# Second layer and last stage in one block, the last stage in eight halves of two batches

**Profile.** How to read it: one execution, slowest core, us unless ns; L and a number is a source line. 1 busy time by engine, 2 the same in 40 slices (tenths; PEclk the granted TensorE clock), 3 DMA queues, 4 the chain that set the end, 5 groups by cost and what they waited for, 6 DMA issues and landing times. The chain is left out here.

```text
span 1319.0 us, 29905 instructions
## 1 busy us (share of the span) xinstructions
PE 1211.2 (92%) x10914; PEld 995.7 (75%) x10914; DVE 923.5 (70%) x1835; ACT 829.3 (63%) x2519; POOL 551.2 (42%) x543
## 2 busy tenths in 40 slices
PE   4789999999998689999999999999999999997666
PEld 3667888788777578888888888888888888885444
DVE  4788988988987467766767676667667666664333
ACT  3688888988876367565665655655656556553332
POOL 4355664654634056333333333334333343332333
PEclk8999999999999989999999999999999999998899
DMA  3330000000000000000000000000000000000111
GB/s 107 134 160 14 18 14 12 16 12 13 2 21 2 0 25 1 10 1 1 10 2 1 9 1 1 10 1 1 9 2 9 1 2 1 1 2 1 44 52 46
DMA packets 18512, 25.40 MB, mean 19 GB/s; under 512 B 1360, under 2 KB 16976, under 8 KB 17872
## 3 DMA queue, kind: packets, MB, share of 16 engines
q1 hardware_dynamic: 18384, 23.69, 5.4%
HBM read 21.58 MB, written 2.10 MB: 18 GB/s over the span
## 5 line engine op out<-in xcount | busy, mean ns | idle before, releaser
L1214 POOL TENSOR_TENSOR prob<-prob,l_z_inv 128x512 f32<-128x512 f32 x256 | 261.3, 1042 | 439.7 <-DVE l_z_inv L1473 439.7
L1386 ACT ACTIVATE prob<-psum,l_neg_max 128x256 f32<-128x256 f32 x512 | 236.0, 473 | 226.9 <-DVE l_neg_max L1467 226.9
L754 ACT ACTIVATE ring_e<-ring_e,neg_max 128x128 f32<-128x128 f32 x512 | 164.2, 407 | 14.5 <-DVE neg_max L923 14.4
L1467 DVE TENSOR_REDUCE l_neg_max<-psum 128x2 f32<-128x512 f32 x256 | 163.9, 681 | 10.1 <-PE psum L1281 10.1
L1293 PEld LDWEIGHTS psum<-ident,prob 128*128 128x128 f32 x1024 | 109.8, 141 | 49.0 <-issue 44.6
L1309 PE MATMUL psum<-pT,vs 128*64 128x256 f32 x1024 | 138.8, 391 | 6.2 <-DVE aTl L1483 6.0
L1293 PE MATMUL psum<-ident,prob 128*128 128x128 f32 x1024 | 140.0, 280 | 0.0
L461 POOL TENSOR_TENSOR ring_e<-ring_e,cross_add 128x512 f32<-128x512 f32 x64 | 85.9, 1360 | 89.8 <-DVE ring_e L918 89.8
L1478 DVE COPY pT<-psum 128x512 f32<-128x512 f32 x128 | 88.0, 688 | 47.8 <-PE psum L1293 47.6
L461 POOL TENSOR_TENSOR ring_e<-ring_e,self_add 128x512 f32<-128x512 f32 x64 | 86.0, 1357 | 62.5 <-DVE ring_e L918 61.8
L1483 DVE TENSOR_TENSOR aTl<-psum,aTh 128x256 fp32r<-128x256 f32 x128 | 54.3, 424 | 73.9 <-ACT aTh L1401 73.9
(11 more groups left out here) (189 smaller groups left out, 3181.4 us busy)
## 6 DMA issues: line engine op xcount, KB each, us to landing
wz_raw<-wz_in SPq DMA_DIRECT2D x2, 1536.0 KB, 14.5
wi_raw<-wi_in SPq DMA_DIRECT2D x2, 1536.0 KB, 19.7
x_in<-x SPq DMA_DIRECT2D x8, 256.0 KB, 2.8
cT<-ctxT SPq DMA_DIRECT2D x8, 256.0 KB, 2.8
w<-w_in SPq DMA_DIRECT2D x2, 1024.0 KB, 8.6
l_ub<-ctx_in SPq DMA_DIRECT2D x8, 256.0 KB, 2.8
cg<-ctx_in SPq DMA_DIRECT2D x4, 512.0 KB, 4.4
out<-fin SPq DMA_DIRECT2D x4, 512.0 KB, 3.2
```

The lines of the kernel that those rows point to most:

```text
L754: last = nc.scalar.activation(e, e, ACT.Exp, bias=neg_max[:, n % RE, h:h + 1])
L1214: pool.tensor_tensor(e, e, z_inv[:, t % RE, h, :].unsqueeze(2).broadcast_to([P, 2, D]), ALU.mult)\
L1386: last = nc.scalar.activation(prob[:, t % RE, h, qt * D:(qt + 1) * D], score_bank[h][:, qt * D:(qt + 1) * D], ACT.Exp, bias=neg_max[:, t % ...
L1467: nc.vector.tensor_reduce(neg_max[:, t % RE, h, :], score_bank[h].rearrange("p (t c) -> p t c", t=2), AX.X, ALU.max, negate=True).then_inc ...
```

**Old kernel.**

- Time, median of 3 runs: 1324.64 us (1319.5 to 1326.64)
- Profiled execution, its own time: 1320.82 us
- Span of the profile: 1319.0 us
- TensorE busy over the span: 1211.2 us (92%)
- VectorE, ScalarE, GpSimd busy: 923.5, 829.3, 551.2 us
- Granted TensorE clock, mean: 0.976

**Computes.**

```python
# _L1, its end
attn_out = jnp.einsum('od,bdl->bol', Wo, attn_vec) + bo[None, :, None]
x = attn_out + z1ss
m = jnp.mean(x, axis=1, keepdims=True)
var = jnp.var(x, axis=1, keepdims=True)
x = (x - m) * jax.lax.rsqrt(var + LN_EPS)
# _L2: x1 = x, x2 = ctx; one head of 16 columns, 256 queries, 256 keys
q = jnp.einsum('bcn,dc->bnd', x1, Wq) + bq
k = jnp.einsum('bcn,dc->bdn', x2, Wk) + bk[:, None]
v = jnp.einsum('bcn,dc->bdn', x2, Wv) + bv[:, None]
attn = jax.nn.softmax(jnp.einsum('bnd,bdm->bnm', q, k), axis=2)
x = jnp.einsum('bcm,bnm->bcn', v, attn) + x1
# _L3: x_2 = ctx
g_x = _conv1x1(g_w, g_b, x_2).transpose(0, 2, 1)
theta_x = _conv1x1(theta_w, theta_b, x).transpose(0, 2, 1)
phi_x = _conv1x1(phi_w, phi_b, x_2)
W = jnp.einsum('bnc,bcm->bnm', theta_x, phi_x) / phi_x.shape[-1]
y = jnp.einsum('bnm,bmc->bnc', W, g_x).transpose(0, 2, 1)
wy = _conv1x1(w_w, w_b, y)
out = bn_gamma * (wy - bn_mean) * rsqrt(bn_var + EPS) + bn_beta + x
```

**Patch.**

`layer1` and `layers23` become one block, `layers123`. The last stage is built by a new function `third_stage`, which gives the engines' programs piece by piece, and these pieces are placed between those of the second layer. The last stage goes in eight halves of two batches. Score banks are double: half n uses the pair n % 2, and `scores(n + 1)` stands at the start of step n. The weights and the first two context loads are issued on SyncE after the second layer's last context load. The first queries and keys, the values of the first two halves and the first scores stand between the second layer's last steps and in its tail; the mean, the variance and the spreading of the last layer norm stand after the last stage's steps 0, 1 and 2. Stores are of two batches, and a context load stands ahead of the store of its step. Probabilities, `pT`, `x2`, `x2b` and `fin` of the last stage lie where the second layer's high weights were.

The diff, cut to its core:

```diff
@@ -119,9 +119,7 @@
         wzl0, wzl1, wil0, wil1 = (ctx.enter_context(nc.sbuf_tensor(n, [P, 3 * NQ], F32R)) for n in (
             "wzl0", "wzl1", "wil0", "wil1"))
         if "B" in phases:
-            layer1(nc, locals())
-        if "C" in phases:
-            layers23(nc, locals())
+            layers123(nc, locals())
         if dbg is not None:
             s_dbg = ctx.enter_context(nc.semaphore("s_dbg"))
...
+    score_bank = [[psum[:, 2 * k + b, :] for b in range(2)] for k in range(2)]
+    product = psum[:, 4:6, 0:D]
+    last_map = psum[:, 4:6, D:2 * D]
+    def step_fills(n):
+        names = [("t", n - 1)] if n > 0 else []
+        names.append(("g", n))
+        if 0 < n < HALVES - 1:
+            names += [("a", n + 1), ("b", n + 1)]
+        names.append(("h", n))
+        if n % 2 == 0 and n + 2 < HALVES:
+            names.append(("qk", n // 2 + 1))
+        return names + [("mean",)] * (n == 0) + [("var",)] * (n == 1) + [("inv0",), ("inv1",)] * (n == 2)
+    order = [("qk", 0), ("a", 0), ("b", 0), ("a", 1), ("b", 1)]
+    for n in range(HALVES):
+        order += step_fills(n)
+    order.append(("t", HALVES - 1))
+    work = Turns(ctx, nc, "l2_work", order, [psum[:, 6 + j, :] for j in range(2)])
+    (scores_done, max_done, exp_done, z_inv_done, probs_done, turned, pv_done, x2_made, x2_biased, maps_done,
+     out_made) = (sem(n) for n in (
+         "scores_done", "max_done", "exp_done", "z_inv_done", "probs_done", "turned", "pv_done", "x2_made",
+         "x2_biased", "maps_done", "out_made"))
...
+        load(1)
+        for n in range(HALVES):
+            if n % 2 == 0 and n // 2 + 2 < ROUNDS:
+                sp.wait_ge(*work.full(("b", n + 1)))
+                load(n // 2 + 2)
+            store(n)
+        for k in range(2):
+            sp.wait_ge(out_written[k], 16 * (HALVES // 2))
...
+        def scores(n):
+            pe.wait_ge(*work.out(("qk", n // 2)))
+            if n < 2:
+                for w in joins["scores_free"][n]:
+                    pe.wait_ge(*w)
+            else:
+                for b in range(2):
+                    pe.wait_ge(copied[b], n - 1)
+            for qt in range(2):
+                for b in range(2):
+                    last = mm(score_bank[n % 2][b][:, qt * D:(qt + 1) * D],
+                              qk[quarter(n, b), 0, qt * P:(qt + 1) * P], qk[quarter(n, b), 1, :],
+                              start=True, stop=True)
+                    if qt == 1:
+                        last.then_inc(scores_done, 1)
+
+        def thetas(n):
+            ps = take(("t", n))
...
+        def times_v(n):
+            for b in range(2):
+                pe.wait_ge(copied[b], n + 1)
+            if n == 0:
+                pe.wait_ge(*joins["product_free"])
+            else:
+
+                pe.wait_ge(out_made, n)
+            for b in range(2):
+                for kt in range(2):
+                    last = mm(product[:, b, :], vpg[:, n % 2, b, kt, 0:P], pT[:, b, kt * D:(kt + 1) * D],
+                              start=kt == 0, stop=kt == 1)
+            last.then_inc(pv_done, 1)
+
...
+        def step(n):
+            if n + 1 < HALVES:
+                scores(n + 1)
+            if n > 0:
+                thetas(n - 1)
+            gram(n)
+            turn(n)
+            if n > 0:
+                last_maps(n - 1)
+            if 0 < n < HALVES - 1:
+                values(n + 1, 0)
+                values(n + 1, 1)
+            times_v(n)
+            heads(n)
+            if n % 2 == 0 and n + 2 < HALVES:
+                queries_keys(n // 2 + 1)
+
+        def end():
+            thetas(HALVES - 1)
+            last_maps(HALVES - 1)
...
+        def step(n):
+            if n > 0:
+                read_thetas(n - 1)
+            read_gram(n)
+            if n + 1 < HALVES:
+                exponentials(n + 1, 0)
+            turned_out(n)
+            if n + 1 < HALVES:
+                exponentials(n + 1, 1)
+            read_heads(n)
+            if n % 2 == 0 and n + 2 < HALVES:
+                read_queries_keys(n // 2 + 1)
+
+        def end():
...
+        def step(n):
+            more = n + 1 < HALVES
+            if more:
+                maxima(n + 1, 0)
+                maxima(n + 1, 1)
+            turned_out(n)
+            if more:
+                inverse_sums(n + 1, 0)
+            if n > 0:
+                output(n - 1)
+            if 0 < n < HALVES - 1:
+                read_values(n + 1, 0)
+            if more:
+                inverse_sums(n + 1, 1)
+            if 0 < n < HALVES - 1:
+                read_values(n + 1, 1)
+            add_x(n)
+
...
-        wo_bank = psum[:, 7, :]
+        wo_bank = psum[:, 5, :]
...
+        joins = {"work_free": [work.out(n, R1 - 1) for n in ("inv0", "inv1")], "product_free": y_done.at(R1),
+                 "scores_free": ((exp_done.at(R1 - 1, 2 * STEPS - 1),),
+                                 tuple(copied[h].at(R1 - 1, STEPS - 1) for h in range(2)))}
+        work3, HALVES, sync3, gpsimd3, tensor3, scalar3, vector3 = third_stage(nc, v, ctx, late, joins)
...
-                inverse_std(i, "k0")
+                scale_and_shift()
+                norms3(0)
+                for n in range(HALVES):
+                    if n + 1 < HALVES:
+                        norms3(n + 1)
+                    if n == 1:
+                        inverse_std(i, ("var",), work3)
+                    bias3(n)
...
+                    if last and t == STEPS - 2:
+                        queries_keys3(0)
+                    if last and t == STEPS - 1:
+                        values3(0, 0)
+                        values3(0, 1)
 
             def tail(i):
                 times_v(i - 1, STEPS - 2)
                 turn(i - 1, STEPS - 1)
                 times_wo(i - 1, PAIRS - 2)
+                scores3(0)
+                values3(1, 0)
                 times_v(i - 1, STEPS - 1)
+                values3(1, 1)
                 times_wo(i - 1, PAIRS - 1)
-                mean(i, "q0")
-                variance(i, "k0")
-                spread(i, "v0b0", 0)
-                spread(i, "q1", 1)
+                for n in range(HALVES):
+                    step3(n)
+                    if n == 0:
+                        mean(i, ("mean",), work3)
+                    if n == 1:
+                        variance(i, ("var",), work3)
+                    if n == 2:
+                        spread(i, ("inv0",), 0, work3)
+                        spread(i, ("inv1",), 1, work3)
+                end3()
...
+                read_queries_keys3(0)
+                round_heads(i - 1, STEPS - 2)
                 copy_turned(i - 1, STEPS - 1)
-                round_heads(i - 1, STEPS - 2)
+                exponentials3(0, 0)
                 round_heads(i - 1, STEPS - 1)
+                exponentials3(0, 1)
+                for n in range(HALVES):
+                    step3(n)
+                end3()
 
             round_z(0)
...
+                read_values3(0, 0)
+                rest_heads(i - 1, STEPS - 2)
                 copy_turned(i - 1, STEPS - 1)
-                rest_heads(i - 1, STEPS - 2)
+                read_values3(0, 1)
+                maxima3(0, 0)
+                maxima3(0, 1)
+                inverse_sums3(0, 0)
+                read_values3(1, 0)
                 rest_heads(i - 1, STEPS - 1)
+                inverse_sums3(0, 1)
+                read_values3(1, 1)
                 residual(i)
-                centre(i, "q0")
-                read_variance(i, "k0")
-                make_diagonal(i)
-                output(i, "v0b0", 0)
-                output(i, "q1", 1)
+                for n in range(HALVES):
+                    step3(n)
+                    if n == 0:
+                        centre(i, ("mean",), work3)
+                    if n == 1:
+                        read_variance(i, ("var",), work3)
+                    if n == 2:
+                        make_diagonal(i)
+                        output(i, ("inv0",), 0, bank=work3)
+                        output(i, ("inv1",), 1, bank=work3)
+                end3()
 
...
```

More of the change, by code:

```diff
@@ L1054, in _, with __init__, psum, first @@
             bodies(dve, body)
-def layer1(nc, v):
+class Turns:
+    def __init__(self, ctx, nc, tag, order, banks):
+        self.place = {key: (k % 2, k // 2) for k, key in enumerate(order)}
+        self.banks = banks
+        self.full_sem = [ctx.enter_context(nc.semaphore(f"{tag}_bank{j}_full")) for j in range(2)]
+        self.out_sem = [ctx.enter_context(nc.semaphore(f"{tag}_bank{j}_read_out")) for j in range(2)]
+    def psum(self, key):
+        return self.banks[self.place[key][0]]
+    def first(self, key):
+        return self.place[key][1] == 0
+    def free(self, key, i=0):
+        j, k = self.place[key]
+        assert k > 0
+        return self.out_sem[j], k
+    def full(self, key, i=0):
+        j, k = self.place[key]
+        return self.full_sem[j], k + 1
+    def out(self, key, i=0):
```

(294 more changed lines are left out.)

392 lines of the change are left out of this document (28 added, 364 removed).

**Estimate beforehand.** The prediction took TensorE to bound the kernel to its end: 1200 us plus 77 of work plus 14 of waits, 1291, less 2, gave a span of 1289, 30 less; so 1324.6 became 1294 us, range 1283 to 1306.

**Effect.** Run time went down by 2.9%.

The kernel after takes 1285.2 us (median of 4 runs, 1283.32 to 1287.96), the one before 1323.67 us (median of 4). The ratio is 0.9713, with a 95% interval of 0.968 to 0.9746: 34 to 42 us less, 38.5 us by the medians. The profiled execution took 1287.96 us, with a span of 1286.2 us; the one before that is shown further up took 1320.82 us. The profiles thus differ by 32.9 us, since the first is the slowest of its kernel's runs and the other one of the fastest.

What follows compares the result with a forecast made beforehand.

Steps and rivals of the forecast that it cites:

- The main cause: From 1200 us to the end at 1319: 77.2 us of TensorE work stay, and other work fills the 41.8 us of waits.
- What stays: Waits of TensorE left after 1200 us: 14 us in the sum.
- 5 at the end: From the last matmuls to the end of the kernel: about 5 us of waiting stay.
- 4 in the last half: In the last stage's last half: 4 us of bare latency stay.
- 5 at the joins: At the seam and at the many small joins: 5 us of waiting stay.
- The busy time: TensorE work after 1200 us: 77.2 us, about 3 us off and about 2.5 us on, entered in the sum as 77 less 2.
- 3 us off for the norm at a higher clock: Last layer norm: about 3 us go, as its matmuls ran at a granted clock of 0.73 before.
- 2.5 us on for scores that fill two row groups: Last stage's scores: 16 matmuls took 1.11 us, eight should take nearly 0.9, so about 2.5 us come on.
- the step from span to median: Whole kernel: a span of 1289 us, 30 us less than before, taken off a time of 1324.6 us to give 1294.
- The way to the other side: Last stage: four engines' queues block each other, eight steps of some 15 us, time 1331 us; slower by over 0.5%: 0.02.

**Why the prediction was right in direction and mechanism, and too small in size.**

The kernel went from 1323.67 to 1285.2 us, ratio 0.9713 (0.968 to 0.9746). The forecast was 1294 us, in a range of 1283 to 1306 us: the time lies in the range, but 8.8 us under its centre.

**The main cause held.** The prediction said that TensorE limits the end of the kernel too, does the same work before and after, and loses its time in waits. The kernel is faster because TensorE waits less there: from the same transposes near the end of the second layer (at 1195.88 us before, at 1198.27 us after) to the end of the span, its idle time fell from 42.1 to 9.8 us, 32.3 of the 35.2 us by which this stretch is shorter. Four groups of waits went; a run puts back or takes out each of the first three:

- Context loads queued behind a store. With them put ahead in the kernel before, and nothing else, it took 1312.07 us, 12 us less than the 1324.04 us of the kernel before beside it.
- The last layer norm in one piece. With it put back in one piece in the kernel after, that took 1298.28 us, 13.1 us more; with the first queries, values and scores put behind it too, 1299.56 us, 14.4 us more. Beside a norm in one piece this early work is thus worth only 1.3 us by the medians (the slowest of the four runs of the one, 1299.4 us, lies above the fastest of the other, 1299.13): what counts is that the norm's chain lies between steps that keep TensorE busy. What spreading the norm brings without the early work, no run shows.
- The softmax behind the scores. With the scores at the end of each step in the kernel after, that took 1311.01 us, 25.8 us more. Its TensorE waited for the probabilities for 8.1 us, but also for the norm and for queries and keys, and it ran at a lower clock.
- The first weights and context, loaded after the second layer had ended. TensorE stood 7.6 us for them in the trace before and for no load in the trace after. No run puts them back alone.

The three runs add up to over 50 us and the change brought 38.5, so they are not shares of the gain. The 25.8 us above all are what the halves (steps of two batches in place of rounds of four) would lose without the scores a step ahead, and not what the kernel before lost there: its waits for the softmax, 6.6 us before the values' matmuls and 2.9 us before the transposes, are 9.5 us. An estimate of the shares comes from these runs: with the norm in one piece and all of the last stage behind it, but the loads early and the scores ahead, the kernel is 24.5 us faster than before. Of these, 12 us are the two later loads and about 7 us the first ones (7.6 us of waiting fell to 0.6 in that kernel's trace), which leaves 5 to 6 us for the halves with the scores ahead. The remaining 14 us are the placement at the seam between the two layers. The rounds of the traces agree that the halves bring little: the loads alone brought four batches from 23.9 to about 19 us, and halves with the step ahead from there to 17.1 us. What the split into halves does by itself, with rounds of four batches and all else as after, no run shows.

**What stays was overestimated.** The prediction put 14 us on the waits that remain after 1200 us: 5 at the end, 4 in the last half, 5 at the joins. The trace after has 9.8 us: 3.4 from the last matmul on, 2.6 in the last half, 3.8 at the joins. That is the term of the span that was mis-sized most, by 4.2 us.

**The busy time was right by two errors that cancel.** The prediction took 3 us off for the norm at a higher clock and put 2.5 us on for scores that fill two row groups in place of four. These terms give 76.7 us of TensorE work after 1200 us (77.2 less 3 plus 2.5; its sum took off 2 in place of 0.5 and so went on with 75), and 76.4 us were measured. But the scores cost 4.5 us more, not 2.5, because 8 matmuls in two row groups took 1.13 us, just what 16 in four had taken (1.15). Against that stood clock time which the prediction counted for the norm alone, as 3 us: the norm's three groups of matmuls took 5.9 us before and 3.3 us after, a gain of 2.6 us, and the rounds' matmuls gained as well. The 64 of the product with V went from 424 to 382 ns each, since the granted clock in the last stage rose from 0.89 and 0.92 (up to and from 1260 us) to 1.00 and 0.96. That the sum came out within 0.3 us is luck.

**The larger part of the miss is the step from span to median.** The span was forecast as 1289 us and measured as 1286.2, 2.8 us off. The forecast then took 30 us off the median of before, which put the time 5 us above that span; measured, the median lies 1 us below it (1285.2 against 1286.2). Those 6 us complete the 8.8. The sum stood on a profiled execution of 1320.82 us, 3 us under its kernel's median, while that of after is 3 us over its own (1287.96 us). The profiles differ by 32.9 us, the medians by 38.5, and the interval of the ratio, 34 to 42 us, holds only the latter. The prediction had no term for how far a profile lies from the median of its kernel, and this part of the miss is chance.

**The way to the other side didn't come.** It was that in-order queues would block each other and make a step last some 15 us. The steady steps took 7.55 us, and 9.58 us where they hold queries and keys, with no wait but 0.96 us for ScalarE in the latter. That the order matters is shown by the kernel with the scores moved to the end of the step: there the waits and the slower clock cost 25.8 us.

**What to carry to other kernels.**

When one engine is the limit, list what it waits for to the end of the program, and ask of each wait which work of a neighbouring stage could stand there: a chain of short instructions over four engines (a norm at the end of a stage) costs little between dense steps, and cost 13 us here in one piece. A load that a later step needs should not stand in a queue behind a store that waits for compute; moving it was one edit and 12 us. Before halving a tile for the sake of overlap, count what the halves lose (here packed row groups, 4.5 us) and what is left to hide a softmax behind. A run that undoes one part of a change gives the price of leaving that part out, which can be far above its share of the gain (25.8 us for the scores ahead, where halves and scores ahead together brought an estimated 5 to 6 us).

**What the runs showed of the hardware.**

In these kernels a wait mostly cost more than its length. With the layer norm in one piece, TensorE's granted clock fell from 1.00 to 0.50, which is 1.2 of 2.4 GHz, within the norm (4.91 us busy of 10). None of the waits there was longer than 2.4 us. The clock was still at 0.50 for dense matmuls after it: the same eight matmuls took 3.75 us instead of 1.73. Putting 14.6 us of waits into the kernel after cost 25.8 us, 11.9 us of it busy time. Taking 8.8 us of waits out of the kernel before brought 12 us by the medians, but 9 us of span between runs with the same mean clock. The Trainium skill, page "TensorE: Matmul & The Clock Gate", section "What's actually happening", says that TensorE's throttled state is the default and that activity releases it. These traces agree: the clock fell where TensorE waited between short groups and rose after dense work, and a wait ahead of dense work could be paid for again in that work.

How much of it is paid differs from run to run. The four runs of the kernel after had mean clocks of 0.985, 0.986, 0.987 and 0.993, and spans of 1286.2, 1284.0, 1283.0 and 1281.6 us. The profile with the loads moved had a clock of 0.84 in the last stretch, the one of before 0.88, though it waited 9.6 us less. The same wait of 2.2 us for VectorE stands three times in either: the eight matmuls to theta, one group behind it, took 1.08 us each time in the trace before, and 1.80, 1.91 and 1.08 us with the loads moved. So gains of some microseconds by such waits are read from medians, and from idle time, rather than from the span of one trace.
